# Counting a digit of a threshold search with three small matmuls instead of a VectorE spread and one

### Which function is being tuned?

```python
q, k, v = (_split_heads(x @ W + b) for W, b in ...)        # b=2, h=16, L=4096, DH=16
scores = jnp.einsum('bhqd,bhkd->bhqk', q, k) * scale
sparsity = scores.max(axis=-1) - scores.mean(axis=-1)
_, top_idx = jax.lax.top_k(sparsity, U)                    # U = 307
q_sel = jnp.take_along_axis(q, top_idx[..., None], axis=2)
attn = jax.nn.softmax(jnp.einsum('bhud,bhkd->bhuk', q_sel, k) * scale, axis=-1)
out = jnp.zeros_like(q).at[bi, hi, top_idx].set(attn @ v)
x = _layernorm(x + out @ Wo + bo)
x = _layernorm(x + _L0_ffn_ref(x, ...))
```

### Which lines change?

The counts of one candidate were spread to their own column by VectorE (`spread`), so that one matmul with a mask of the head's rows (`same`) summed all candidates. Now there are three masks, each of a head's rows of one candidate, and one matmul with one column for each candidate reads the counts directly. The plan has an empty search step where the spread stood in the main pass, and none in the tail. Beside that, two empty steps ahead of each search are gone, the step that follows the first search (`ka`, `qgzero`) comes ahead of its wait, and that wait no longer asks for the values of the second batch (`v1`).

```diff
@@ select(g)
-        for _ in range(2 * gaps):
-            yield []
         yield [("flip", g, bank())]
...
             yield [("cmp", g, i, on)] + ([("sel", g, i)] if i < n else [])
-            yield [("spread", g, i)]
+            for _ in range(gaps):
+                yield []
             bk = bank()
             yield [("cnt", g, i, bk), ("digit", g, i, on, bk)]
@@ prelude(g)
-        while state["arranged"] < HEAD0[g] or "v1" not in done:
+        yield [("ka", 0), ("qgzero",)] if g == 0 else []
+        while state["arranged"] < HEAD0[g]:
             yield []
-        yield [("ka", 0), ("qgzero",)] if g == 0 else []
@@ schedule()
             step = next(sel, None) or []
-            if step and step[0][0] == "spread":
-                plan.extend(step)
-                step = []
@@ tensor
             def cnt(g, i, bank):
                 rows, w = rows_of(g), DIGITS[i][1]
                 o = claim(bank)
-                pe.wait_ge(sel_sp, 16 * g + i + 1)
-                pe.matmul(o[0:rows, 0:w], same[:].rearrange("p h q -> p (h q)")[0:rows, 0:rows], spread[0:rows, 0:w],
-                          start=True, stop=True).then_inc(sel_pe, 1)
+                pe.wait_ge(sel_cmp, 16 * g + i + 1)
+                for j in range(w):
+                    r = pe.matmul(o[0:rows, j:j + 1], same[j][:].rearrange("p h q -> p (h q)")[0:rows, 0:rows],
+                                  counted[0:rows, 0:1], start=True, stop=True)
+                r.then_inc(sel_pe, 1)
@@ vector
-            def spread_(g, i):
-                rows = rows_of(g)
-                dve.wait_ge(sel_cmp, 16 * g + i + 1)
-                dve.wait_ge(sel_pe, SEL0[g] + 1 + i)
-                dve.tensor_scalar(spread[0:rows, :], of_which[0:rows, :], counted[0:rows, 0:1], None,
-                                  ALU.mult).then_inc(sel_sp, 1)
@@ gpsimd, setup
-                pool.wait_ge(q_pool, seq.mark(pool.memset(same[:], 1.0)))
...
+                for j in range(NJ):
+                    pool.wait_ge(q_pool, seq.mark(pool.memset(same[j][:], 1.0)))
...
-                for j in range(NJ):
-                    pool.tensor_scalar(of_which[:, j:j + 1], which[:, 0:1], float(j + 1), None, ALU.is_equal)
```

More of the change, by code:

```diff
@@ L493, in attention_rwkv @@
         counted = sb("counted", [128, 1])
-        spread = sb("spread", [128, NJ])
-        same = sb("same", [128, HM, NJ * NQ])
+        same = [sb(f"same{j}", [128, HM, NJ * NQ]) for j in range(NJ)]
         which = sb("which", [128, 16])
-        of_which = sb("of_which", [128, NJ])
         steps = sb("steps", [128, len(DIGITS), 2])
@@ L564, in attention_rwkv @@
         sel_thr = sem("sel_thr")
-        sel_st, sel_cmp, sel_sp, sel_pe, sel_lim, sel_key, sel_m = (sem(n) for n in (
-            "sel_st", "sel_cmp", "sel_sp", "sel_pe", "sel_lim", "sel_key", "sel_m"))
+        sel_st, sel_cmp, sel_pe, sel_lim, sel_key, sel_m = (sem(n) for n in (
+            "sel_st", "sel_cmp", "sel_pe", "sel_lim", "sel_key", "sel_m"))
         sel_sl, sel_f, sel_ob, sel_tk, sel_oa, sel_ix = (sem(n) for n in (
@@ L1425, in _ @@
             stages = dict(xtev=xtev, kbar=kbar, kev=kev, split=split, main=main, cap=capture, parts=parts, cmp=cmp,
-                          spread=spread_, digit=digit, cut=cut, need=need_, rank1=rank1, rank2=rank2, slots=slots, ob=ob, oa=oa, idx=idx,
+                          digit=digit, cut=cut, need=need_, rank1=rank1, rank2=rank2, slots=slots, ob=ob, oa=oa, idx=idx,
                           st=st, otr=otr, f2=f2, f2s=f2s, f3=f3, f5=f5, f7=f7, f8=f8, f9=f9)
@@ L1468, in setup @@
                 pool.memset(XT[:, NT * XW:], 0.0)
-                pool.wait_ge(q_pool, seq.mark(pool.memset(same[:], 1.0)))
[L1470 to L1475, removed]
+                for j in range(NJ):
+                    pool.wait_ge(q_pool, seq.mark(pool.memset(same[j][:], 1.0)))
+                    pool.wait_ge(q_pool, seq.mark(pool.affine_select(
+                        out=same[j][:], in_=same[j][:], compare_op=ALU.is_ge, fill=0.0, base=-NQ * j,
+                        pattern=[[-NJ * NQ, HM], [0, NJ * NQ]], channel_multiplier=1)))
+                    q = seq.mark(pool.affine_select(
+                        out=same[j][:], in_=same[j][:], compare_op=ALU.is_ge, fill=0.0, base=NQ * j + NQ - 1,
+                        pattern=[[NJ * NQ, HM], [0, NJ * NQ]], channel_multiplier=-1))
+                pool.wait_ge(q_pool, q)
                 pool.wait_ge(q_pool, seq.mark(pool.memset(which[:], 0.0)))
```

### What did one profiled run look like?

How to read it: one execution, slowest core, us unless ns; L and a number is a source line. 1 busy time by engine, 2 the same in 40 slices (tenths; PEclk the granted TensorE clock), 3 DMA queues, 4 the chain that set the end, 5 groups by cost and what they waited for, 6 DMA issues and landing times.

```text
span 3320.6 us, 59464 instructions
## 1 busy us (share of the span) xinstructions
PE 3018.5 (91%) x16132; PEld 1397.0 (42%) x16132; DVE 2964.2 (89%) x6092; ACT 2804.8 (84%) x6118; POOL 1571.8 (47%) x2741
## 2 busy tenths in 40 slices
PE   6999899999999999998998999999998998996587
PEld 3333333344434433443443544444444443444376
DVE  4999999998999899999898999899999899997588
ACT  5999889988998999898898888699987799894455
POOL 3223022224644553553364664666555653557754
PEclk8999999999999999999999999999999999997799
DMA  6343333342251131124112244122261223112122
GB/s 185 84 116 90 86 78 83 88 9 39 40 34 33 27 40 33 21 36 32 33 34 43 49 51 44 30 40 40 37 51 33 38 40 15 33 21 15 16 87 67
DMA packets 263681, 163.67 MB, mean 49 GB/s; under 512 B 168947, under 2 KB 242867, under 8 KB 259251
## 3 DMA queue, kind: packets, MB, share of 16 engines
q1 hardware_dynamic: 255250, 156.41, 27.6%
q0 software_dynamic: 6144, 1.37, 0.5%
q10 hardware_dynamic: 1952, 2.10, 0.2%
HBM read 111.86 MB, written 47.86 MB: 48 GB/s over the span
## 4 chain that ended last, share of the span: by engine, by line
DVE 36%; PE 25%; ACT 21%; issue 15%; POOL 2%; DMA 1%; ACTq 0%; DVEq 0%; SPq 0%; POOLq 0%
DVE JK L1174 28%; ACT AB L1026 18%; PE DP L762 7%; PE CP L752 4%; PE CP L743 4%; ACT E L1061 2%; DVE SPr L1174 1%; DVE VF L1393 1%; PE PV L891 1%; DVE fst L1352 1%; PE PV L868 1%; PE BP L832 1%; PE PV L869 1%; PE BP L853 1%; DVE SCR L1312 1%
## 5 line engine op out<-in xcount | busy, mean ns | idle before, releaser
L1174 DVE CUSTOM_DVE_ANT_0 JK<-DP,AB 128x1024 bf16<-128x1024 f32 x2048 | 2464.3, 1222 | 235.9 <-ACT AB L1026 87.1
L1026 ACT ACTIVATE AB<-CP 128x512 f32<-128x512 f32 x4096 | 2292.4, 623 | 248.1 <-PE CP L743 179.5
L762 PE MATMUL DP<-KS,QS 128*128 128x512 f16 x4096 | 1237.7, 384 | 67.5 <-DVE SPr L1174 56.0
L1614 POOL TENSOR_TENSOR SCR<-E 128x307 f16<-128x307 f32 x966 | 672.0, 708 | 533.7 <-ACT E L1061 528.0
L743 PE MATMUL CP<-KS,QS 128*128 128x512 f16 x2048 | 794.1, 388 | 41.9 <-ACT AB L1026 18.2
L752 PE MATMUL CP<-KS,QS 128*128 128x512 f16 x2048 | 794.0, 388 | 31.3 <-ACT AB L1026 0.4
L762 PEld LDWEIGHTS DP<-KS,QS 128*128 128x128 f16 x4096 | 356.3, 99 | 385.1 <-DVE SPr L1174 196.4
L1061 ACT ACTIVATE E<-BP 128x307 f32<-128x307 f32 x912 | 435.7, 478 | 35.4 <-PE BP L853 32.6
L743 PEld LDWEIGHTS CP<-KS,QS 128*128 128x128 f16 x2048 | 197.5, 96 | 497.3 <-ACT AB L1026 434.8
L752 PEld LDWEIGHTS CP<-KS,QS 128*128 128x128 f16 x2048 | 197.2, 96 | 392.7 <-ACT AB L1026 355.3
L853 PE MATMUL BP<-QT,KA 128*128 128x307 f16 x912 | 269.7, 296 | 20.9 <-ACT QT L1053 19.6
(11 more groups left out here) (397 smaller groups left out, 3090.9 us busy)
## 6 DMA issues: line engine op xcount, KB each, us to landing
KS<-KTC SPq DMA_DIRECT2D x256, 128.0 KB, 4.9
QS<-QSC SPq DMA_DIRECT2D x512, 64.0 KB
KA<-KTC SPq DMA_DIRECT2D x128, 128.0 KB, 4.0
QN<-SCR SPq DMA_DIRECT2D x16, 544.0 KB, 3.4
SCR<-in_L_attn_x SPq DMA_DIRECT2D x16, 512.0 KB, 5.5
AO<-E SPq DMA_DIRECT2D x16, 512.0 KB, 7.0
VF<-in_L_attn_x SPq DMA_DIRECT2D x64, 128.0 KB, 2.2
VF<-AO SPq DMA_DIRECT2D x64, 128.0 KB, 2.2
```

Of the source, the lines that this page charges most:

```text
L762: r = pe.matmul(o[:, 512 * j:512 * j + 512], qs, ks[j][:, 0, :], start=True, stop=True)
L1026: act.activation(AB[p % 3][:, 512 * j:512 * j + 512], BANK["C%d" % j], ACT.Abs).then_inc(ab_full, 1)
L1174: dve.tensor_tensor_reduce(out=JK[p % 2][:], in0=BANK["D%d" % u], in1=AB[p % 3][:], scale=1.0, scalar=0.0, op0=ALU.add, op1=ALU.max, accum ...
L1614: pool.tensor_tensor(EL[a % NE], E[a % NE][:], EH[a % NE], ALU.subtract).then_inc(el_g, 1)
```

### What were the times without the change?

| | |
|---|---|
| median of 3 runs | 3319.61 us (3314.59 to 3322.5) |
| the profiled execution, its time and span | 3322.5 us, 3320.6 us |
| PE busy | 3018.5 us (91%), 16132 instructions |
| DVE busy | 2964.2 us (89%), 6092 |
| ACT busy | 2804.8 us (84%), 6118 |
| POOL busy | 1571.8 us (47%), 2741 |
| line 1174, row maximum on DVE | 2464.3 us, 2048 of 1222 ns |
| line 1026, absolute value on ACT | 2292.4 us, 4096 of 623 ns |
| chain that ended last | DVE 36%, PE 25%, ACT 21%, issue 15% |

### What happened to the run time?

The edit cost 1.2% of the run time.

The changed kernel takes 3358.85 us (median of 4 runs, 3357.48 to 3361.5) against 3319.15 us before (also of 4 runs). The ratio, taken over all runs of both kernels, is 1.0117, 95% interval 1.0105 to 1.013, so the change is 38.8 us slower. The profiled execution has a span of 3358.7 us.

A forecast was written before the change was run, and what follows sets the result against it. The main pass was taken to end last, with ScalarE and VectorE near full inside a search and TensorE in order between them. Terms -10 + 24 + 3 - 6 = +11 us took 3319.6 to about 3331 us, range 3303 to 3358.

The forecast's parts named there:

- the gaps: Two empty steps ahead of each search's transpose, removed: claimed to stay off the path, counted as zero.
- the tail: After the main pass, a digit gives up a spread and one attention step: minus 6 us, most steps running later.
- the spreads: VectorE spreads removed from 112 main-pass digits: 15 to 25 us if all counted, half expected, so minus 10 us.
- the products: Two more float32 products a digit on TensorE: 0.3 us in five searches (24 us), 0.1 us in two (3 us).
- The wait for the second batch's values: Behind the first search: claimed long met when that search ends, so counted as zero.
- The strongest way to the other side: TensorE's idle time hides products, VectorE saves 25 us, tail gives 8 more: near 3290 us; chance of faster 0.24.

### Why the prediction had the right direction and under a third of the size

The prediction was 3331 us, 11 us slower. The measured loss is 39 us, and 3358.85 us is a microsecond above the upper end of the range of 3303 to 3358 us. **Two causes make the loss: 30 us because TensorE makes three float32 products for a digit instead of one, in front of the score products, and 15 us because the transpose that opens a search waits on TensorE for the capture of the row maxima; some 6 us come back from VectorE.** The two causes were each measured alone: the product issued three times with everything else kept took 30 us more (23 to 37 us by its interval), the kernel before without the two empty steps ahead of each search took 15 us more (9 to 21 us). The 6 us are the difference of two runs whose intervals overlap. The sum is 39 us; that it meets the measured loss to the microsecond is luck, as each of the two causes is known to some 7 us. Of the 28 us that the prediction missed, 15 are the gaps, 6 the tail, 4 the spreads and 3 the products.

- **The products, predicted 27 us, measured 30 us: right in mechanism and sum, wrong in the price of a load.** The count stands ahead of the score products on TensorE, and in one digit of the second search ScalarE's wait for the next product behind a count grew from 0.21 us to 0.63 us. The prediction took the two weight loads of one product as 0.28 us and so 0.56 us for the four more. In the changed kernel six loads take 0.70 us in the searches of five heads, so four more cost 0.42 us, because the loads overlap: a single one is recorded with 0.18 us. In the searches of three heads, with 72 columns, the loads grew from 0.20 to 0.46 us, by 0.26 us. The prediction let 0.3 us a digit reach the loop in five searches and 0.1 us in two, and that is what came: with the product issued three times, five of the searches of the main pass grew by 22.3 us for 75 digits, 0.30 us each, and the two with the most other work on VectorE by 3.3 us for 30 digits, 0.11 us each. Its count of digits was a little high, as the first digit of a search adds no product: 75 and 30 make 25.5 us and not 27. By the Trainium skill, a weight load costs by its columns ("TensorE: Matmul & The Clock Gate", on LDWEIGHTS); the page's 1.2 columns a nanosecond would make, as an estimate, 100 ns for 120 columns. The trace agrees with it: (0.70 - 0.18) / 5 = 0.104 us between the starts of the loads. A product with one column takes as long as one with three, as the medians of 224 and 226 ns show. So splitting three columns over three products nearly triples the time for which the score products are held up, from 0.23 to 0.66 us.

- **The gaps, predicted 0 us, measured 15 us: the step that failed.** The prediction said that the gaps before a search, two empty steps ahead of its transpose, stay off the path, so it put them at nothing. It looked at what an empty step does, which is nothing, and not at what it keeps apart. The capture on VectorE needs the last row maximum of a head, and the transpose needs the capture. With two slots between them TensorE had issued the score products of the next slots first, and the wait was over when it came to the transpose: in the main pass it never waited for the capture. Without them TensorE waited 13.9 us at six searches (up to 3.8 us at one) with all score products queued behind it, and VectorE then ran out of work: 1.28 us idle after one row maximum at the third search, where it had been idle for 0.61 us after three. With the gaps put back, the changed kernel lost 24 us instead of 39. With the same two gaps moved behind the transpose, so that the search and nearly all attention keep their slots, the kernel before lost 10 us, with 12.4 us of these waits. So the place of the transpose is the larger part of the 15 us; the other 5 us, in which search and attention run two slots earlier, are not resolved.

- **The spreads, predicted minus 10 us, measured about minus 6 us: not told apart.** With three products in both kernels, leaving the spread out gave 6 us by ratios of 1.009 and 1.0072, whose intervals overlap, so both 0 and 10 us are possible. Making each spread twice cost 18 us, 15.1 us of it in the main pass, 8.9 us of that in the two searches with the most other work on VectorE. So a spread with its wait does cost time in the main pass.

- **The tail, predicted minus 6 us, measured 0: wrong in size.** The tail search did become 10 us shorter (43.2 us against 53.1 us), but the attention steps that had run beside it ran later, and what follows was 10.5 us longer (274.6 us against 264.1 us). The prediction saw that the steps would run later and still kept part of the gain; in these traces they came back in full. Of the whole change the tail shows 315.8 us before and 319.9 us after.

- **The wait for the second batch's values, predicted 0: right.** The plan is the same with and without it.

The strongest way to the other side had TensorE's products hide in its idle time. They did not: issuing them alone cost 30 us, though in the two searches with the most other work on VectorE three quarters of their time did hide (0.11 us a digit of 0.42). TensorE's share of busy time is 91% in both kernels and tells nothing of this; the wait of ScalarE behind a count does.

### What carries over to other kernels?

In a plan that several in-order engines share, an empty step ahead of a cross-engine step is distance between producer and consumer: before one is removed, find what that step waits for and count how many slots of other work the engine has in front of it. Price a small product by its weight load and by what is queued behind it, not by the columns that it streams; here three products of one column held up the work behind them for 0.66 us, one product of three columns for 0.23 us. Which engine can take extra work changes from stage to stage: the searches that hid most of TensorE's extra products were those that paid most for an extra VectorE instruction. A shorter serial chain gained nothing here, as the work that ran beside it still had to run: measure the stretch and the one behind it together.

### What did the runs show of the hardware?

Float32 weight loads overlap each other more than their records suggest: one load is recorded with 0.18 us at 120 columns, six back to back take 0.70 us, 0.104 us from start to start; at 72 columns two take 0.20 us and six 0.46 us, 0.065 us from start to start. Each float32 product appears as two loads and two matmuls (256 of each for the 128 counts of the kernel before, 736 for the 368 of the changed kernel), where a float16 product appears as one of each (2048 of each for the product of line 743, one a slot).
